# Context scores from un-normalised rows, a transposed gate, sums on GpSimd, and new instruction lists in a decoder block kernel

## The chip, the cores and the metric

One program runs on all 8 cores of a Trainium2 chip. Each core has 2 of the 16 batch entries and needs nothing from the others. The metric is the device time of the slowest core in microseconds (us). The engines of a core are PE (matrix products), DVE (VectorE), ACT (ScalarE), POOL (GpSimd) and SP (it only issues DMAs here). Each works through its own list in order, and semaphores tie the lists together.

## The reference

`x` is (16, 512, 256), the context `ctx` is (16, 64, 256). Three residual steps follow each other:

```
u0 = layernorm(x);  q, k, v = u0 @ W.T + b
x  = x + softmax(causal(q k.T / 16)) @ v
u1 = layernorm(x);  h = u1 @ ctx.T              # 64 columns
x  = x + (gelu(h) * h) @ ctx
u2 = layernorm(x) @ H                           # H: Hadamard 256 / 16
x  = x + round(clip(u2 / s)) * s @ ternary(W_ffn).T   # s = max|u2| / 7 of each row
```

The layer norms have no gain and no bias. In the second step all three weights are the context itself.

## The kernel before, in words

A core has B = 2 batches of NT = 4 tiles of 128 rows by C = 256 columns. Attention is done with each operand split in two f16 parts (hi and lo), of which three products are summed: `query` (three groups of products), `value`, `scores`, `prob_transposes` and `attend` on PE; the hi parts are written by ACT (`input_hi`, `query_hi`, `value_hi`, `prob_hi`), the lo parts by DVE (`input_lo`, `query_lo`, `value_lo`, `prob_lo`). `exps` on ACT needs the row maxima of `maxima` on DVE. `attended` (L738) adds the residual `xv` and writes `x2`.

What follows attention runs over five units, `UNITS` (L43): three pairs of tiles and two single tiles, `(0,0,2) (0,2,2) (1,0,2) (1,2,1) (1,3,1)`, numbered 0 to 4. For each unit:

- the cross step: `attended_stats` (DVE), `unit_rstd` (POOL, a power of -0.5), `shift` (L596, DVE) and `normalise` (L449 on ACT for units 0 to 2, L604 on DVE for 3 and 4) make normalised rows `xn1`; `normalised_transposes` (PE), `normalised_taken` (ACT, to `uT1`), `context_scores` (L1045, PE: the context is the stationary operand, twice side by side so that all 128 output rows are filled, and the rows of x come out as columns), `gelu` (ACT), `gated` (L747, DVE), `gated_context` (L1054, PE), `cross_attended` (L752, DVE) write `x3`.
- the last step: `crossed_stats`, `unit_rstd`, `halves` (L315 on POOL for units 0 to 2, L758 on DVE for 3 and 4: sum and difference of the two halves of a row, the first butterfly of the Hadamard product), `sums_transposes`, `sums_taken`, `hadamard`, `quant_floor` and `quant_scale` (L767, L775), `rounding`, `quant_transposes`, `quantised_taken`, `ternary`, then `ffn_taken` with `ffn_weighted` (units 0 and 1) or `ffn_scaled` (units 2 to 4), and `add_residual`.

The order on each engine is written out by hand at the end of its block: POOL L345 to L370, ACT L493 to L547, DVE L804 to L887, PE L1105 to L1170. SP issues all loads in one order (L262 to L275): `wk`, `wq`, the four halves of x with `wvT` between them, `late`, `wfT`, `ctxT`, `ctx`; the output of a unit goes out when `y_ready` of it is set. The ternary weights of the last step hang on `weights_abs` (L415, ACT, needs `wfT`), `ternary_sums` (PE), `ternary_scale` and `ternary_steps` (L668, DVE).

## Time and profile before

| | |
|---|---|
| runs | 72.86, 72.88, 73.95 us; median 72.88 |
| the profiled execution | 72.38 us; its slowest core (core 2) spans 70.6 us |
| spans of the eight cores | 69.6 to 70.6 us |
| mean granted clock of the cores | 0.925 (core 2), 0.924 (core 7), 0.965 to 0.979 (the others) |
| busy on core 2 | PE 61.5, weight loads 44.1, DVE 55.9, ACT 40.6, POOL 26.3 us |
| loads | 2.88 MB read, nearly all before 17.6 us; 1.05 MB written |

The profile shows one execution on its slowest core. What is outside the span (72.38 - 70.6 = 1.8 us) is launch and end. A busy PE is not PE at its peak, since matmuls overlap: how long one holds the next back is read from the distance of their starts. The slices of the page are 1.765 us each.

### The profile page before, as it was taken

The numbers are of one execution on the slowest core, as the hardware profiler recorded it, in microseconds if no ns is written. First come the engines' busy times: TensorE is split into PE (matmuls) and PEld (weight loads), VectorE is DVE, ScalarE is ACT, GpSimd is POOL, SyncE is SP. The second block draws the span as 40 slices with busy tenths as digits, with TensorE's granted clock in tenths as the row PEclk, the third lists the DMA queues.
The fourth block names the chain that finished last, engine by engine and source line by source line (L and its number), as shares of the span: only waits on it lengthen the run. The fifth ranks groups of instructions, "written<-read, shape, count | busy, mean of one in ns | idle before, by whom it ended". The sixth has DMA issues, their size and how long they took to land.

```text
span 70.6 us, 1261 instructions; the slowest of 8 cores (69.6 to 70.6 us)
## 1 busy us (share of the span) xinstructions
PE 61.5 (87%) x407; PEld 44.1 (63%) x407; DVE 55.9 (79%) x190; ACT 40.6 (57%) x91; POOL 26.3 (37%) x37
## 2 busy tenths in 40 slices
PE   3999999999989899999999999989999956596610
PEld 1338957338846646898599898778987834373100
DVE  4000785999997499999998999998999999978650
ACT  3302446418598397254888995771295847893400
POOL 3000160003294000009700308939809195397700
PEclk9999999999999999999999999999999999555555
DMA  0977099971000000000000000000000000400362
GB/s 0 209 181 230 13 202 326 179 254 42 9 5 0 0 0 0 5 0 0 0 9 0 0 0 0 0 0 0 0 0 0 9 0 5 149 0 0 149 223 74
DMA packets 2390, 4.01 MB, mean 57 GB/s; under 512 B 272, under 2 KB 656, under 8 KB 2384
## 3 DMA queue, kind: packets, MB, share of 16 engines
q1 hardware_dynamic: 2240, 3.87, 19.4%
q10 hardware_dynamic: 144, 0.07, 0.3%
q8 instruction: 3, 0.05, 0.3%
q14 instruction: 3, 0.02, 0.1%
HBM read 2.88 MB, written 1.05 MB: 56 GB/s over the span
## 4 chain that ended last, share of the span: by engine, by line
PE 59%; DVE 32%; issue 3%; ACT 2%
PE bank L895 39%; PE bank L902 9%; DVE st L562 4%; PE bank L950 3%; DVE sums L764 3%; PE bank L1019 2%; DVE x L744 2%; DVE amax L780 2%; DVE q_lo L698 2%; DVE x L755 2%; DVE xT_lo L692 2%; PE bank L1070 2%; ACT qT L482 1%; DVE gated_h L749 1%; PE bank L1041 1%
## 5 line engine op out<-in xcount | busy, mean ns | idle before, releaser
L304 POOL TENSOR_TENSOR rstd<-var,mhalf 128x2 f32<-128x2 f32 (+1 forms) x10 | 6.5, 652 | 20.3 <-DVE var L616 17.1
L562 DVE BATCH_NORM_STATS2 st<-x 128x6 f32<-128x512 f32 x10 | 7.0, 697 | 5.7 <-DMA x<-in_x 5.6
L902 PE MATMUL bank<-warm 128*128 128x512 bf16 x21 | 7.7, 495 | 1.2 <-DVE warm L566 1.2
L298 POOL TENSOR_TENSOR rstd<-var,mhalf 128x2 f32<-128x2 f32 x4 | 2.9, 713 | 15.6 <-DVE var L579 15.6
L895 PE MATMUL bank<-late_sb,uT 128*128 128x128 f32 x32 | 5.2, 304 | 0.7 <-ACT uT L468 0.6
L438 ACT ACTIVATE prob<-bank,ebias,exp_scale 128x128 f32<-128x128 f32 (+3 forms) x8 | 4.9, 618 | 1.5 <-DVE ebias L717 1.5
L895 PE MATMUL bank<-v_hi,pT_hi 128*128 128x256 f16 x20 | 5.5, 273 | 0.0
L895 PE MATMUL bank<-v_lo,pT_hi 128*128 128x256 f16 x20 | 5.5, 273 | 0.0
L895 PE MATMUL bank<-v_hi,pT_lo 128*128 128x256 f16 x20 | 5.5, 273 | 0.0
L895 PEld LDWEIGHTS bank<-late_sb,uT 128*128 128x128 f32 x32 | 4.4, 207 | 1.7 <-issue 1.7
L902 PEld LDWEIGHTS bank<-warm 128*128 128x128 bf16 x21 | 2.6, 129 | 3.9 <-issue 2.5
L320 POOL TENSOR_TENSOR sums<-x 128x256 f32<-128x256 f32 x6 | 4.3, 734 | 1.8 <-DVE x L755 1.8
L895 PE MATMUL bank<-xT_hi,q_hi 128*128 128x128 f16 (+3 forms) x16 | 4.7, 299 | 0.3 <-DVE v_lo L704 0.3
L312 POOL TENSOR_TENSOR xv<-x,late_sb 128x1024 f32<-128x1024 f32 x2 | 4.7, 2355 | 0.0
L895 PE MATMUL bank<-ternT,qT 128*128 128x256 f16 x16 | 3.5, 347 | 1.3 <-ACT qT L482 1.3
L895 PE MATMUL bank<-xT_hi,q_lo 128*128 128x128 f16 (+3 forms) x16 | 4.7, 299 | 0.0
L895 PE MATMUL bank<-xT_lo,q_hi 128*128 128x128 f16 (+3 forms) x16 | 4.7, 299 | 0.0
L468 ACT ACTIVATE uT<-bank 128x512 f32<-128x512 f32 (+1 forms) x5 | 2.6, 511 | 3.6 <-PE bank L1070 3.6
L895 PE MATMUL bank<-ctx_sb,gated_h 128*128 128x256 f32 x16 | 4.5, 391 | 0.2 <-DVE gated_h L749 0.2
L895 PE MATMUL bank<-uT,cT_sb 128*128 128x256 f32 (+1 forms) x20 | 4.3, 339 | 0.0
L476 ACT ACTIVATE rounded<-bank,rnd,qinv 128x256 f32<-128x256 f32 x8 | 4.2, 572 | 0.2 <-DVE qinv L783 0.2
L342 POOL TENSOR_TENSOR yout<-ytmp,x 128x512 f32<-128x512 f32 x3 | 3.9, 1308 | 0.7 <-DVE ytmp L794 0.5
(126 smaller groups left out, 170.5 us busy)
## 6 DMA issues: line engine op xcount, KB each, us to landing
x<-in_x SPq DMA_DIRECT2D x4, 256.0 KB, 5.2
out_y<-yout SPq DMA_DIRECT2D x3, 256.0 KB, 2.4
late_sb<-in_late SPq DMA_DIRECT2D x1, 320.0 KB, 6.3
wk_sb<-in_wk SPq DMA_DIRECT2D x1, 256.0 KB, 3.2
wq_sb<-in_wq SPq DMA_DIRECT2D x1, 256.0 KB, 4.1
wvT_sb<-in_wvT SPq DMA_DIRECT2D x1, 256.0 KB, 3.0
wfT_sb<-in_wffnT SPq DMA_DIRECT2D x1, 256.0 KB, 7.1
cT_sb<-in_ctxT SPq DMA_DIRECT2D x1, 256.0 KB, 7.5
```

The lines of the kernel that those rows point to most:

```text
L298: nc.gpsimd.tensor_tensor(rstd0[b][:, tiles], var0[b][:, tiles], mhalf[:, tiles], ALU.pow)\
L304: nc.gpsimd.tensor_tensor(rstd[k][u][:], var[k][u][:], mhalf[:, 0:UNITS[u][2]], ALU.pow)\
L312: nc.gpsimd.tensor_tensor(xv[b][:], xb[b][:], bv_sb.unsqueeze(1).broadcast_to([P, NT, C]), ALU.add)\
L320: nc.gpsimd.tensor_tensor(sums[b][:, span(u), j, :], x3[b][:, span(u), 0:P], x3[b][:, span(u), P:2 * P], op).then_inc(sums_ready[u], 1)
L342: nc.gpsimd.tensor_tensor(yout[b][:, span(u)], ytmp[b][:, span(u)], x3[b][:, span(u)], ALU.add)\
L438: nc.scalar.activation(prob[b][:, i, 0:w], score_bank(b, i)[:, 0:w], ACT.Exp, bias=ebias[b][:, i:i + 1], scale=exp_scale[:, 0:1], accum_ou ...
L468: nc.scalar.activation(uT2[u][:], place_b(u).rearrange("p (k t) -> p k t", k=KC), ACT.Copy)\
L476: nc.scalar.activation(rounded[u][:, j, :], place_a(u)[:, j * C:(j + 1) * C], ACT.Identity, bias=rnd[:, 0:1], scale=qinv[u][:, j:j + 1]).t ...
L562: return nc.vector.bn_stats(dst.rearrange("p i s -> p (i s)"), src[:, first:first + 2, :].rearrange("p i c -> p c i"))
L764: nc.vector.tensor_tensor(sums[b][:, span(u), j, :], x3[b][:, span(u), 0:P], x3[b][:, span(u), P:2 * P], op).then_inc(sums_ready[u], 1)
L895: ins = mm(out, a, b, start=(first and j == 0), stop=(last and j == len(pairs) - 1))
L902: mm(WF_BANK[:], warm[:, 0:P], warm[:], start=True, stop=True)
```

## The change

The cross step no longer normalises rows ahead of the product. The raw `x2` is transposed (`attended_transposes`), and the mean is taken out of the context: `centred` = ctx minus its mean over the 256 columns, made once from `context_sums` (two products on PE with ones) and `context_centred` (one DVE pass). `context_scores` has the rows of x as stationary operand and 64 columns of the centred context as moving one, so rows of x stay on partitions; `rstd` is then a scale for each partition in `gelu` and in `gated`, one instruction for each tile. The gate has to be transposed once (`gate_transposes`, `gated_taken`) ahead of `gated_context`, where a pair of tiles shares one transpose and is separated by a context that is padded with zeros (`ctx_sb` in two copies, two loads and two memsets). `shift`, `normalise` and `xn1` are gone. `halves` of units 3 and 4 is called on POOL. `input_with_bias` is called for half batches. `quant_scale` loses its last operations to `output_step`, called later. All four lists are in a new order; several helpers take one tile instead of several so that the lists can interleave them. In the order of ACT, `weights_abs` now comes ahead of `query_hi(0)`; in that of DVE, `ternary_steps` comes ahead of `value_lo(0, 1)`.

```diff
-        ctx_sb = sb("ctx_sb", [P, B, C], F32)
-        cT_sb = sb("cT_sb", [P, KC, B, 2, F], F32)
+        ctx_sb = sb("ctx_sb", [P, 2, B, C], F32)
+        cT_sb = sb("cT_sb", [P, KC, B * F], F32)
+        centred = sb("centred", [P, KC, B * F], F32)
...
-            sp.dma_start(cT_sb[:].rearrange("p k b t f -> p (k b t f)"), ctxT).then_inc(ld_cT, 16)
-            sp.dma_start(ctx_sb[0:F], ctx_kv).then_inc(ld_ctx, 16)
+            sp.dma_start(cT_sb[:].rearrange("p k f -> p (k f)"), ctxT).then_inc(ld_cT, 16)
+            sp.dma_start(ctx_sb[0:F, 0], ctx_kv).then_inc(ld_ctx, 16)
+            sp.dma_start(ctx_sb[F:2 * F, 1], ctx_kv).then_inc(ld_ctx, 16)
...                                                        # POOL, from its fourth call on
-            input_rstd(1, slice(0, NH), 3)
-            input_rstd(1, slice(NH, NT), 4)
-            input_with_bias(0)
+            input_rstd(1, slice(0, 2), 3)
+            input_rstd(1, slice(2, 4), 4)
+            input_with_bias(0, 0)
+            input_with_bias(0, 1)
+            input_with_bias(1, 0)
+            input_with_bias(1, 1)
+            ternary_weights()
             unit_rstd(1, 0)
-            input_with_bias(1)
             unit_rstd(1, 1)
             unit_rstd(1, 2)
-            ternary_weights()
-            halves(0)
             unit_rstd(1, 3)
             unit_rstd(1, 4)
+            halves(0)
             unit_rstd(2, 0)
             halves(1)
             unit_rstd(2, 1)
             halves(2)
+            halves(3)
+            halves(4)
             unit_rstd(2, 2)
+            unit_rstd(2, 3)
             ffn_weighted(0)
+            unit_rstd(2, 4)
             add_residual(0)
-            unit_rstd(2, 3)
-            unit_rstd(2, 4)
...                                                        # ACT
+            def attended_taken(u):
                 act.wait_ge(uT1_psum, u + 1)
                 nc.scalar.activation(uT1[u][:], place_a(u).rearrange("p (k t) -> p k t", k=KC), ACT.Copy)\
                     .then_inc(uT1_ready, 1)
             def gelu(u):
+                act.wait_ge(rstd_ready[1], u + 1)
                 act.wait_ge(h_psum, u + 1)
-                nc.scalar.activation(gel[u][:], place_b(u)[:, 0:UNITS[u][2] * P], ACT.Gelu, scale=root_of(u))\
-                    .then_inc(gelu_ready, 1)
+                for j in range(UNITS[u][2]):
+                    cols = slice(j * F, (j + 1) * F)
+                    ins = nc.scalar.activation(gel[u][:, cols], place_b(u)[:, cols], ACT.Gelu,
+                                               scale=rstd[1][u][:, j:j + 1])
+                ins.then_inc(gelu_ready, 1)
+            def gated_taken(u):
+                n = UNITS[u][2]
+                act.wait_ge(gT_psum, u + 1)
+                nc.scalar.activation(gT[u][0:n * F], place_a(u)[0:n * F, 0:P], ACT.Copy).then_inc(gT_ready, 1)
...
             value_weights_hi()
-            query_hi(0)
-            value_hi(0)
             weights_abs()
+            query_hi(0, 0)
+            query_hi(0, 1)
+            normalise_input(1, 0)
+            normalise_input(1, 1)
+            value_hi(0, 0)
...                                                        # DVE
+            def context_centred():
+                dve.wait_ge(ld_cT, 16)
+                dve.wait_ge(context_sum, 1)
+                dve.wait_ge(wf_psum, 1)
+                nc.vector.scalar_tensor_tensor(centred[:], SUM_PART.unsqueeze(1).broadcast_to([P, KC, B * F]), -1.0 / C,
+                                               cT_sb[:], ALU.mult, ALU.add).then_inc(centred_ready, 1)
             def gated(u):
                 dve.wait_ge(gelu_ready, u + 1)
-                nc.vector.scalar_tensor_tensor(gated_h[u][:], place_b(u)[:, 0:UNITS[u][2] * P], root_of(u), gel[u][:],
-                                               ALU.mult, ALU.mult).then_inc(g_ready, 1)
+                for j in range(UNITS[u][2]):
+                    cols = slice(j * F, (j + 1) * F)
+                    ins = nc.vector.scalar_tensor_tensor(gated_h[u][:, cols], place_b(u)[:, cols], rstd[1][u][:, j:j + 1],
+                                                         gel[u][:, cols], ALU.mult, ALU.mult)
+                ins.then_inc(g_ready, 1)
...
             query_scales()
+            m_low()
             input_hi(0, (1,))
             wv_scales()
-            m_low()
-            input_lo(0)
+            input_lo(0, 0)
+            input_lo(0, 1)
+            input_var(1, 0, slice(0, 2))
             value_weights_lo()
+            input_var(1, 1, slice(2, 4))
+            input_shift(1, slice(0, 2), 3)
+            query_lo(0, 0)
+            query_lo(0, 1)
+            input_shift(1, slice(2, 4), 4)
+            context_centred()
+            maximum(0, 0)
             ternary_scale()
+            value_lo(0, 0)
+            ternary_steps()
+            value_lo(0, 1)
...                                                        # DVE, the part from unit 0's gate on
+            attended(1, 2)
             gated(0)
             attended_stats(3)
+            attended(1, 3)
             gated(1)
             attended_stats(4)
+            cross_attended(0)
+            crossed_stats(0)
+            gated(2)
+            gated(3)
+            gated(4)
             cross_attended(1)
+            quant_floor(0)
             crossed_stats(1)
+            cross_attended(2)
             quant_scale(0)
             quant_floor(1)
+            output_step(0)
             cross_attended(3)
             cross_attended(4)
-            halves(3)
+            quant_scale(1)
+            crossed_stats(2)
+            crossed_stats(3)
+            output_step(1)
             quant_floor(2)
+            crossed_stats(4)
             quant_scale(2)
...                                                        # PE, from value on
+            value(0, 0)
+            context_sums()
             ternary_sums()
+            scores(0, 0)
+            value(0, 1)
             input_transposes(1, range(NT))
+            scores(0, 1)
+            scores(0, 2)
             query(1)
+            scores(0, 3)
...
+            attend(1, 2)
+            attend(1, 3)
+            gate_transposes(0)
+            attended_transposes(2)
+            attended_transposes(3)
             gated_context(0)
+            attended_transposes(4)
+            gate_transposes(1)
+            context_scores(2)
+            context_scores(3)
+            context_scores(4)
+            gated_context(1)
+            gate_transposes(2)
+            gate_transposes(3)
             sums_transposes(0)
+            gate_transposes(4)
+            gated_context(2)
             hadamard(0)
             sums_transposes(1)
+            gated_context(3)
+            gated_context(4)
             hadamard(1)
```

## Rows read from the trace of the kernel before

**Rows 1.** The page, part 2: PE's granted clock, tenths of full speed, 40 slices.

```profile
PEclk9999999999999999999999999999999999555555
```

**Rows 2.** Stretches: us, busy of PE, PEld, DVE, ACT, POOL, granted clock, DMA share, GB/s.

```profile
12.00:20.00 8.00, 7.61 (x56) 4.73 (x55) 7.86 (x22) 4.58 (x9) 1.81 (x3) 1.00 0.48 122
20.00:25.00 5.00, 4.70 (x31) 3.15 (x29) 3.48 (x13) 3.54 (x10) 1.88 (x1) 1.00 0.00 2
...
32.00:40.00 8.00, 8.00 (x68) 6.42 (x66) 7.63 (x28) 6.29 (x17) 2.79 (x3) 1.00 0.01 2
```

**Rows 3.** The chain of waits: start us, us, what.

```profile
38.32 0.44 PE bank L1041 x4
...
56.56 1.43 DVE sums L764 x2
...
60.59 0.42 DVE sums L764 x2
...
67.85 0.42 DVE yout L801
```

**Rows 4.** Groups by form: line, engine, operation, shapes, count | busy us, mean ns | idle before.

```profile
L600 DVE TENSOR_SCALAR shift<-st,rstd 128x1 f32<-128x1 f32 x6 | 1.0, 205 | 0.0
L608 DVE TENSOR_SCALAR xn<-x,mv,rstd 128x256 f32<-128x256 f32 x2 | 0.8, 404 | 0.0
L749 DVE SCALAR_TENSOR_TENSOR gated_h<-bank,gel 128x128 f32<-128x128 f32 x2 | 0.6, 286 | 0.0
L648 DVE SCALAR_TENSOR_TENSOR m_lo<-bank,wsc_m,m_hi 128x256 f16<-128x256 f32 x2 | 0.9, 476 | 0.0
```

**Rows 5.** PE in order of time: start us, us, line, shapes, count of records (two a float32 product).

```profile
7.35 0.95 PE L895 MATMUL bank<-early_sb,wk_sb 128*128 128x1 f32 x8
8.16 0.38 PE L902 MATMUL bank<-warm 128*128 128x512 bf16 x1
...
39.57 1.06 PE L895 MATMUL bank<-uT,cT_sb 128*128 128x256 f32 x4
40.47 0.60 PE L1019 MATMUL bank<-early_sb,prob 128*128 128x128 f32 x4
...
51.84 1.13 PE L895 MATMUL bank<-late_sb,uT 128*128 128x128 f32 x8
52.80 0.61 PE L895 MATMUL bank<-uT,cT_sb 128*128 128x128 f32 x4
```

**Rows 6.** ACT and SP in order of time, and a DMA group (KB, us to landing).

```profile
15.59 1.27 ACT L424 ACTIVATE q_hi<-bank,q_bias 128x512 f16<-128x512 f32 x2 [1.77 <-PE bank L895]
...
9.35 0.43 SPq L273 DMA_DIRECT2D wfT_sb<-in_wffnT  x1
...
wfT_sb<-in_wffnT SPq DMA_DIRECT2D x1, 256.0 KB, 7.1
```

**Rows 7.** The tile sums on DVE, 56.4 to 58.1 us: ns min/median/max, first and last start.

```profile
L764 DVE TENSOR_TENSOR sums<-x x2: 278/794/1309, 56.5 to 57.7; 128x128 f32<-128x128 f32 x2
```

**Rows 8.** POOL in order of time.

```profile
52.76 1.41 POOL L320 TENSOR_TENSOR sums<-x 128x256 f32<-128x256 f32 x2 [1.79 <-DVE x L755]
...
56.38 1.27 POOL L334 TENSOR_TENSOR ytmp<-yrow,wsb 128x512 f32<-128x512 f32 x1 [1.55 <-issue]
```

**Rows 9.** DVE in order of time, 52.8 to 64.5 us.

```profile
52.79 0.69 DVE L562 BATCH_NORM_STATS2 st<-x 128x6 f32<-128x512 f32 x1
...
53.59 0.14 DVE L616 TENSOR_SCALAR var<-st 128x1 f32<-128x1 f32 x1
...
54.41 0.69 DVE L780 TENSOR_REDUCE amax<-bank 128x2 f32<-128x512 f32 x1
...
55.82 0.74 DVE L755 TENSOR_TENSOR x<-bank,x 128x256 f32<-128x256 f32 x2
...
63.61 0.42 DVE L780 TENSOR_REDUCE amax<-bank 128x1 f32<-128x256 f32 x1 [0.34 <-PE bank L895]
...
64.32 0.16 DVE L783 RECIPROCAL qinv<-step 128x1 f32<-128x1 f32 x1
```

More of the change, by code:

```diff
@@ L993, in value, with scores @@
                         ins.then_inc(v_psum, 1)
[L995 removed]
+            def scores(b, i):
                 pe.wait_ge(ld_late, 16)
[L998 to L1013 removed]
@@ new lines, in scores, with prob_transposes @@
+                products(out[:, 0:w], pairs, last=False)
+                mm(out[:, rows], idh, msk, start=False, stop=True).then_inc(scores_psum, 1)
+            def prob_transposes(b, i):
+                pe.wait_ge(prob_ready, NT * b + i + 1)
+                for j in range(i + 1):
+                    ins = nc.tensor.transpose(score_bank(b, i)[:, j * P:(j + 1) * P],
+                                              prob[b][:, i, j * P:(j + 1) * P], idf)
+                ins.then_inc(pT_psum, 1)
@@ L1202 @@
         ctx = ctx_1024[own]
[L1204 removed]
+        ctxT = rows(np.transpose(ctx, (2, 0, 1)).reshape(C, per_core * F)).reshape(P, -1)
         maps.append({f"in_{name}": np.ascontiguousarray(a)
```

523 lines of the change are left out of this document (249 added, 274 removed).

## The prediction

> **What bounds the kernel now.** I read the stretches first, then the chain of waits, then the lists of single engines in order of time. Between 32 and 40 us PE is busy all the time and DVE 7.63 of 8 us; between 12 and 25 us PE idles for 0.39 + 0.30 us in all [rows 2]. So from the first products of the queries to the last of attention the kernel runs at PE's pace, with DVE close behind. After 52 us the chain of waits lies nearly always on DVE: its list is full, and each unit's end hangs on its place in that list. On that stretch stand two pieces for the sums and differences of units 3 and 4, 1.43 and 0.42 us [rows 3]. The first is mostly a wait: of its two instructions one took 278 ns and the other 1309 ns [rows 7], while POOL worked on a product from 56.38 to 57.65 us [rows 8]. The end is a latency: the scale of unit 4 is there at 64.48 us [rows 9], the last addition ends at 68.27 us [rows 3], and the store brings the span to 70.6. PE's clock is granted in full until 60 us and at half speed after it [rows 1].
>
> The two bounds change hands in the new order at one place, so I sum in two legs: PE up to the second Hadamard product of a pair, then DVE up to unit 4's scale, then the tail.
>
> **What PE gains and loses.** The score products of a pair were two of 256 columns at 0.90 us (39.57 to 40.47 [rows 5]). They become four with 64 columns, each with its own float32 weights. No row has 64 columns. From below: four products with 1 column and weights of their own took 0.81 us (7.35 to 8.16 [rows 5]), 0.20 each; from above: four with 128 columns took 0.96 (51.84 to 52.80 [rows 5]), 0.24 each. I take 0.22, and a pair costs 0.88: as much as before, between 0.81 and 0.96; the five units together move by -0.3 to +0.3 us. The gate's transposes are five at 0.11 us (four took 0.44 [rows 3]), +0.55. The context's column sums are two float32 products of 128 columns, 0.24 each as the upper end: +0.45. PE therefore has about 1.0 us more to do, and nothing is taken from it; the row transposes stay, with raw rows in place of normalised ones.
>
> **The early wait.** ACT now takes the absolute values of the FFN weights ahead of the high part of batch 0's queries. Those weights are issued at 9.35 us and land 7.1 us later, at 16.45 [rows 6]. The high parts, which began at 15.59 [rows 6], then begin only after a pass of 0.63 us (half of the 1.27 for two of this size), at 17.1, and end at 18.35; DVE's low part of the second ends about 0.7 later, at 19.05. PE has by then done half of the values, the context's sums and the ternary sums, and stands for some 0.7 us; a further 0.3 goes before batch 1's transposes, since ACT's normalising passes queue behind the same wait. Against it the low query weights are made earlier on DVE and save PE 0.5 us, and the 0.7 us that it idled before in this stretch [rows 2] are mostly covered by the finer interleaving. I followed the four lists by hand to the last score product of batch 1: it ends within 0.1 us of the time before, when what is moved past it is counted alike and the 0.45 of the context's sums is in. Ends for this leg: -0.9 us if nothing waits for the weights, +0.9 if the port below is met twice.
>
> **First leg, to the Hadamard product of unit 1.** It ended at 52.8 us (the start of the next group [rows 5]). In the new order the score products of unit 4 and the contexts of units 3 and 4 also come ahead of it: 0.45 + 2 x 0.45 = 1.35 us. The five gate transposes add 0.55; the context's sums 0.45. That makes 55.15; small idle pieces of before that vanish take off some 0.3: 54.9. The chain of one unit is no longer the limit there: statistics and power run beside transposes and scores, and the gate's transpose with its copy on ACT (about 0.29 us, by the 286 ns of a pass of that size [rows 4]) is covered by other units' products, except at unit 0. The two context loads and the second memset are covered (they are wanted after 45 us); ACT loses six normalising passes and is no bound.
>
> **Second leg, DVE to unit 4's scale.** DVE in the new list has by 55.4 us passed its additions of units 3 and 4; it cannot be earlier, as it is held at about 50 us by the gated context of unit 1 on PE. Before, it began those additions at 55.82 and reached the scale at 64.48 [rows 9], 8.66 us later. From this I take the additions, 0.66; both pairs of sums, 1.85 [rows 3], as they now run on POOL (two of 256 columns took 1.41 there [rows 8]; for 128 columns I take 0.5 each, between 0.2 and 0.7, off the path since DVE has 3 us of other work before it wants the result); and the idle 0.34 before the last maxima [rows 9]. I add unit 1's quantisation scale, which now comes behind them, 55.82 - 54.41 = 1.4, less the output step moved out, which is paid again lower: 1.3 in all, and unit 2's statistics, 53.73 - 52.79 = 0.9 [rows 9]. 8.66 - 0.66 - 1.85 - 0.34 + 1.3 + 0.9 = 8.0, so the scale comes at 63.4. The shifts (six at 205 ns) and two normalising passes (404 ns each [rows 4]) vanish from DVE too, 1.8 to 2.0 us; but they lie ahead of 50 us, where the new order leaves DVE waiting for PE, and I credit them with nothing beyond that. Centring the context costs one pass of 256 columns, 476 ns [rows 4], while DVE has room; gating one pair by two passes of 64 columns instead of one of 256 costs about the same (one pass of 128 is 286 ns [rows 4]; a pass of 64 between 0.15 and 0.29, I take 0.2).
>
> **Tail.** Before, 68.27 - 64.48 = 3.8 us. Now ACT rounds unit 4 without waiting behind unit 3's copy, 0.5 less, while unit 3's last addition (0.33) is put ahead of unit 4's: 3.6. The end is at 67.0 instead of 68.27, 1.3 us earlier. I take 1.2, for one short collision at the port.
>
> The profiled execution, 72.38 us with a span of 70.6, would come to 71.2; it stands 0.5 us under the median of the runs, and I carry the difference to the median: 72.88 - 1.2 = **71.7 us**.
>
> **A rule that bears on it.** The row first: DVE's sum with two operands in SBUF took 1309 ns instead of 278 while POOL was at work [rows 7, 8]. The Trainium skill (SBUF — State Buffer, Who interferes with whom) says that a DVE instruction with two SBUF inputs contends with a GpSimd one that reads SBUF, and that whoever issues first holds the shared pair for its whole instruction. The trace agrees with its 1.0 us. By that rule alone the sum above would lose more, as the second rival has it.
>
> **The rivals.**
> - More is gained (chance 0.27). On the other cores the FFN weights may land a microsecond earlier relative to their work, and both early stalls (0.7 + 0.3 us) vanish; PE is the bound behind them, so they come off the end: 71.7 - 1.0 = 70.7. For it: the weights' landing is set by loads, not by the list. Against it: core 2 is the slowest core and there they land at 16.45 [rows 6].
> - The port (0.15), the case on the other side. POOL adds the bias to x in four pieces now, from about 17.4 to 22.5 us, each of some 1.3 us (by the 1.27 of a 512-column pass [rows 8]), and DVE's two ternary steps, both with two SBUF inputs, come at 21 us, ahead of the values' low part, the maxima and the exps of batch 0. If each waits out one POOL instruction, DVE is 2 x 1.0 = 2.0 us late (1309 - 278 ns each [rows 7]); with the 0.5 us of slack there 1.5 reach PE: 71.7 + 1.5 = 73.2, slower than before. It decides where the two together cost over 1.7 us. Against it: in rows 7 only the first of two neighbours waited; the second started at once, with 278 ns, and then the price is 0.3 us.
> - PE all the way (0.13). Where PE stays the bound to 55 us and the interleaving recovers nothing, its 1.0 us more and the 0.7 of early stall eat the gain: 71.7 + 1.0 = 72.7.
> - The clock falls earlier (0.07). With PE idle in pieces between 55 and 60 us, the half clock [rows 1] may come some 4 us sooner; the products there, about 2 us of them, take twice as long, half of it in the shadow of DVE: 72.7.
>
> **How the numbers follow.** The forecast has 0.38. Its own range is 70.9 to 72.5, from the two ends of the early leg in part (0.8 either way). A measurement of this kernel can tell 2% from no change: faster means under 71.42, slower over 74.34. Faster: all of the first rival (0.27) and a third of the forecast (0.13), 0.40. Slower: the port with a late clock, or waits of the new order that I have followed wrongly, 0.10. Within 2%: 0.50. The range for 8 in 10 goes from 70.3 (the first rival with part of the spread) to 73.3 (the port).
>
> **What would show it.** Right: PE nearly without idle time from 19 to 55 us with one gap before the first scores, whose releaser is DVE's low part of the queries; the score products at 0.22 us apart; DVE full from 50 to 63.5 us with no sums on it; the reciprocal of unit 4 about 1 us earlier than 64.48. Wrong: the first scores starting before 18.5; ternary steps that last over 1 us each; a clock that falls before 58 us; DVE idle for more than 1 us behind 50 us, which would mean that PE, ACT or POOL's power of unit 4, queued behind the weighting of unit 0's output, has become the bound; PE's score products above 0.24 us.

## The result, and the profile after

| | before | after |
|---|---|---|
| runs in one comparison, us | median 72.88 of 5 | median 75.32 of 5 |
| ratio of the comparable runs | 1 | 1.0066, interval 1.0037 to 1.0095 |
| profiled execution, us | 72.38 | 73.25 |
| its slowest core, span | core 2, 70.6 | core 3, 71.4 |
| busy there: PE, DVE, ACT, POOL | 61.5, 55.9, 40.6, 26.3 | 60.9, 55.4, 38.5, 28.8 |

The median of 75.32 contains executions in which the chip gave some cores a lower clock; they are left out of the ratio, on both sides. So the change costs 0.7%, about 0.5 us: against the median of before, 72.88 us, that is 73.4. I had forecast a gain of 1.2 us, to 71.7.

The cores of an execution start their work at different moments, since their loads land at different moments. To compare kernels I use the start of a core's first query product as its zero and say "after the query start". On core 3 it is at 13.46 us, on core 2 of before at 12.47. Three moments tell nearly all of the time: the start of the last reciprocal (the scale of unit 4), the end of the last addition, and the end of the span. The first two are taken after the query start. The third, less the end of the last addition, is the last store.

| all eight cores | before | after |
|---|---|---|
| scale of unit 4 | 51.52 on six cores, 51.85 and 51.81 on cores 2 and 7 | 50.85 to 50.88 on cores 1, 3, 4, 5; 51.1 to 51.7 on 0, 2, 6, 7 |
| from there to the last addition's end | 3.54 on six, 3.95 on 2 and 7 | 3.91 to 4.58, median 4.36 |
| last store | 2.2 to 2.6, median 2.38 | 2.6 to 2.9, median 2.75 |

So the scale is earlier, as forecast, and the rest gives it back. From the cores of before at full clock to cores 1 and 3 to 5 after: scale -0.67; from the scale to the last addition +0.82 (4.36 - 3.54); last store +0.37. The sum is +0.52 us, or 0.7% of 72.9. (The 4.36 and the last store are medians of all eight cores. On cores 1, 3, 4 and 5 alone the stretch from the scale to the last addition took 4.03 to 4.36, so the agreement with the ratio is good to some 0.1 us and no better.)

The page's clock digits of core 3, then stretches of it (us, busy of PE, PEld, DVE, ACT, POOL, granted clock, DMA share, GB/s), against [rows 1, 2]:

```profile
PEclk9999999999999999999999999999999999995555
...
12.00:20.00 8.00, 7.60 (x53) 4.96 (x51) 7.70 (x26) 4.91 (x11) 3.37 (x4) 1.00 0.43 131
20.00:25.00 5.00, 4.73 (x38) 3.43 (x35) 5.00 (x7) 2.51 (x5) 4.37 (x4) 1.00 0.02 5
32.00:40.00 8.00, 7.53 (x66) 5.87 (x65) 7.70 (x27) 4.64 (x14) 0.56 (x1) 1.00 0.01 2
...
60.00:66.00 6.00, 2.94 (x21) 2.02 (x20) 4.66 (x22) 4.43 (x11) 5.50 (x5) 0.85 0.12 45
```

Between 20 and 25 us DVE is busy without a gap, with only 7 instructions where it had 13 in 3.48 us [rows 2]. Its list in order of time shows why, with POOL's beside it (start us, us, line, what):

```profile
20.52 0.68 DVE L698 SCALAR_TENSOR_TENSOR v_lo<-bank,v_hi 128x512 f16<-128x512 f32 x1
21.12 1.57 DVE L669 SCALAR_TENSOR_TENSOR tern_p<-wsb,wfT_sb 128x512 f32<-128x512 f32 x1
22.61 1.75 DVE L671 SCALAR_TENSOR_TENSOR tern_n<-wsb,wfT_sb 128x512 f32<-128x512 f32 x1
24.29 0.68 DVE L698 SCALAR_TENSOR_TENSOR v_lo<-bank,v_hi 128x512 f16<-128x512 f32 x1
...
18.41 5.40 POOL L306 TENSOR_TENSOR xv<-x,late_sb 128x512 f32<-128x512 f32 x4
```

The two ternary steps take 3.3 us while POOL adds the bias; in the kernel before, where POOL was idle beside them, each took 0.68. The busy digits hide a wait: a DVE instruction that stands at a port counts as busy.

The end of core 3 on PE and the first additions and the last scale on DVE, in order of time; the bracket is the idle time before and what ended it:

```profile
63.34 0.38 PE L1129 MATMUL bank<-late_sb,rounded 128*128 128x128 f16 x4 [1.49 <-ACT rounded L470]
64.59 1.01 PE L919 MATMUL bank<-ternT,qT 128*128 128x256 f16 x4 [0.87 <-ACT qT L476]
65.40 0.63 PE L1129 MATMUL bank<-late_sb,rounded 128*128 128x128 f16 x4
66.47 1.01 PE L919 MATMUL bank<-ternT,qT 128*128 128x256 f16 x4 [0.44 <-ACT qT L476]
...
55.74 0.74 DVE L758 TENSOR_TENSOR x<-bank,x 128x256 f32<-128x256 f32 x2
...
64.31 0.16 DVE L785 RECIPROCAL qinv<-step 128x1 f32<-128x1 f32 x1
...
67.92 0.75 DVE L806 TENSOR_TENSOR yout<-ytmp,x 128x256 f32<-128x256 f32 x2
```

PE stands for 1.49, 0.87 and 0.44 us. Its clock is at half, 1.2 GHz instead of 2.4, from about 64.3 us on (36 nines in the digits, 1.785 us each), and a group of ternary products takes 1.01 us.

### The profile page after: what moved, and what is told of

The parts are those of the page before. It is cut to its first block, busy times and chain, and to the rows that moved or that the text cites. A ratio compares the mean times of both kernels' runs of the same rounds, so it can differ in the third digit from the quotient of the medians.

```text
span 71.4 us, 1319 instructions; the slowest of 8 cores (70.4 to 71.4 us)
## 1 busy us (share of the span) xinstructions
PE 60.9 (85%) x428; PEld 45.2 (63%) x428; DVE 55.4 (78%) x183; ACT 38.5 (54%) x93; POOL 28.8 (40%) x43
## 4 chain that ended last, share of the span: by engine, by line
PE 44%; DVE 28%; ACT 10%; DMA 7%; issue 4%; SPq 1%; DVEq 0%; ACTq 0%
PE bank L919 35%; DMA wq_sb<-in_wq 7%; DVE q_lo L693 4%; DVE xT_lo L688 3%; PE bank L1066 3%; ACT qT L476 3%; ACT rounded L470 3%; DVE negmax L704 2%; DVE tern_n L671 2%; DVE tern_p L669 2%; PE bank L1107 2%; ACT yrow L484 2%; DVE xn L595 2%; DVE st L571 2%; DVE v_lo L698 2%
## 5 line engine op out<-in xcount | busy, mean ns | idle before, releaser
L314 POOL TENSOR_TENSOR sums<-x 128x256 f32<-128x256 f32 (+1 forms) x10 | 5.9, 619 | 1.4 <-DVE x L758 1.4
L306 POOL TENSOR_TENSOR xv<-x,late_sb 128x512 f32<-128x512 f32 x4 | 5.4, 1378 | 0.0
L919 PE MATMUL bank<-late_sb,uT 128*128 128x128 f32 x32 | 4.6, 280 | 0.1
L736 DVE SCALAR_TENSOR_TENSOR x<-bank,oscale,xv 128x256 f32<-128x256 f32 x8 | 3.8, 476 | 0.9 <-PE bank L919 0.9
L919 PE MATMUL bank<-ctx_sb,gT 128*128 128x256 f32 (+1 forms) x16 | 4.3, 394 | 0.0
L704 DVE TENSOR_REDUCE negmax<-bank 128x1 f32<-128x128 f32 (+3 forms) x8 | 3.8, 481 | 0.4 <-PE bank L1040 0.4
```

The lines of the kernel that those rows point to most:

```text
L306: nc.gpsimd.tensor_tensor(xv[b][:, tiles], xb[b][:, tiles], bv_sb.unsqueeze(1).broadcast_to([P, NH, C]), ALU.add).then_inc(xv_ready, 1)
L314: nc.gpsimd.tensor_tensor(sums[b][:, span(u), j, :], x3[b][:, span(u), 0:P], x3[b][:, span(u), P:2 * P], op).then_inc(sums_ready[u], 1)
L704: nc.vector.tensor_reduce(negmax[b][:, i:i + 1], score_bank(b, i)[:, 0:(i + 1) * P], AX.X, ALU.max, negate=True).then_inc(max_ready, 1)
L736: nc.vector.scalar_tensor_tensor(x2[b][:, i, :], score_bank(b, i)[:, 0:C], oscale[b][:, i:i + 1], xv[b][:, i, :], ALU.mult, ALU.add).then_ ...
L919: ins = mm(out, a, b, start=(first and j == 0), stop=(last and j == len(pairs) - 1))
```

## The experiments

The kernels e1 to e4 ran on one chip beside the same runs of the kernel before; so did e5, e7, e10 and e12 on a second chip, e8, e13 and e14 on a third, and e15 on a fourth. The changed kernel was not run again beside any of them. So a difference of half a per cent between two ratios of different groups is weak evidence, and what an edit did is read from the moments inside the kernel first. "Scale" and "end" are the two moments after the query start, on the cores of a kernel that agree (half of them or more). By the 2% that I count as a change only e10 differs from the kernel before (it is slower), e15 is unclear, and all others are the same; several intervals still exclude 1.

| kernel | ratio [95%] | scale | end | last store, median |
|---|---|---|---|---|
| before | 1 | 51.52 | 55.06 | 2.38 |
| after | 1.0066 [1.0037, 1.0095] | 50.85 | 54.9 to 55.9 | 2.75 |
| e1 ternary steps late | 0.996 [0.9921, 1.0] | 49.98 | 53.9 to 55.2 | 2.80 |
| e2 absolute values late | 1.0001 [0.997, 1.0033] | 50.85 | 54.9 to 55.5 | 2.70 |
| e3 zero products | 0.9988 [0.9956, 1.002] | 50.84 | 54.61 | 2.93 |
| e4 unit 1 on DVE | 1.0119 [1.0067, 1.0172] | 50.85 | 55.22 | 3.02 |
| e5 the edits of e1, e2, e3 | 0.9854 [0.9816, 0.9892] | 49.98 | 53.74 | 3.02 |
| e12 e5, sums on DVE | 0.9921 [0.9893, 0.9949] | 50.97 | 54.38 | 2.80 |
| e10 new cross step, old lists | 1.1202 [1.1158, 1.1246] | 59.6 to 60.8 | 63.4 to 64.7 | 2.39 |
| e7 before, sums on POOL | 0.9906 [0.9871, 0.9942] | 51.02 | 54.62 | 2.42 |
| e13 e7, powers ahead | 0.9874 [0.9842, 0.9906] | 49.99 | 53.54 | 3.29 |
| e14 e13, zero products | 0.9861 [0.9827, 0.9895] | 50.32 | 54.31 | 2.37 |
| e8 before, zero products | 0.9937 [0.9913, 0.9961] | 51.54 | 55.07 | 2.45 |
| e15 e13, one store less | 0.9773 [0.9688, 0.9859] | 49.98 | 53.54 | 2.31 |

**The port (e1).** In DVE's list of the changed kernel:

```diff
             value_lo(0, 0)
-            ternary_steps()
             value_lo(0, 1)
...
             exp_bias(0, 1)
+            ternary_steps()
             value_lo(1, 0)
```

> The changed kernel with DVE's two ternary steps moved from behind the first low values of batch 0 to behind the second exp bias of batch 0, when POOL no longer adds the bias to x. Port theory: each step lasts 0.68 us instead of 1.57 and 1.75; the low values that follow come 3.2 us earlier, the wait of PE for them (0.38 us) and most of its wait for the low queries of batch 1 (0.47 us) vanish, and the scale of unit 4 comes 0.6 to 0.9 us earlier: ratio to the kernel before about 0.995 to 1.0 instead of 1.007. Rival (PE is the bound throughout and has 1.0 us more work; the port costs nothing that PE feels): the steps shorten as said, the scale of unit 4 moves by less than 0.2 us, ratio 1.005 to 1.01.

Core 3, DVE in order of time:

```profile
26.17 0.68 DVE L669 SCALAR_TENSOR_TENSOR tern_p<-wsb,wfT_sb 128x512 f32<-128x512 f32 x1
26.77 0.68 DVE L671 SCALAR_TENSOR_TENSOR tern_n<-wsb,wfT_sb 128x512 f32<-128x512 f32 x1
```

Each step is back at 0.68, on all cores. On cores 0, 1, 3, 5 and 7 the scale of unit 4 comes 0.87 us earlier, and the first scores of batch 1 move by as much (18.52 after the query start instead of 19.4). So of the 1.96 us that DVE lost at the port, 0.87 reached the path. The ratio falls by 1.1%, which is 0.8 us, as the port theory expected. On cores 2, 4 and 6 the scale comes at 50.28, 50.89 and 50.62, because the FFN weights are late there. Core 4, the slowest of that execution:

```profile
16.34 0.63 ACT L414 ACTIVATE wf_abs<-wfT_sb 128x512 f32<-128x512 f32 x1 [2.59 <-DMA wfT_sb<-in_wffnT]
19.14 0.22 PE L919 MATMUL bank<-xT_hi,q_hi 128*128 128x128 f16 x1 [0.56 <-DVE q_lo L693]
```

Its first scores begin 6.84 us after the query start, where the five cores have 5.92 to 5.94, and its scale is late by the same 0.9.

The edit also takes the 0.68 us of each step to another place in the list, so the gain could be that of the place and not of the port. The cores of the changed kernel decide it. From the first scores of batch 0 to the scale of unit 4 every core of e1 took 44.03 to 44.06 us. In the changed kernel, with the steps in their first place, cores 0, 2, 6 and 7 took 44.04 or 44.05 as well; they lost only 0.37 to 1.02 us at the port. Cores 4 and 5 lost 1.78 and 1.71 and took 44.74 and 44.67, cores 1 and 3 lost 1.98 and 1.96 and took 44.95 and 44.92. So the place costs nothing, about 1.1 us of a loss is absorbed on the way, and what goes beyond it arrives in full.

**The early wait (e2).** In ACT's list:

```diff
-            weights_abs()
             query_hi(0, 0)
             query_hi(0, 1)
+            weights_abs()
```

> The changed kernel with ACT's absolute values of the FFN weights put behind the high queries of batch 0. Early-wait theory: on cores whose loads come late against their work (PE waits 0.8 us before the first scores for the low queries, on four of eight cores) that wait falls to under 0.3 us and the scale of unit 4 comes 0.3 to 0.8 us earlier. Rival (the slowest core is the one whose work starts latest, and there DVE's own list, not the wait, sets the low queries): on the cores that start last nothing moves, and the time of the kernel, set by the slowest, stays within 0.3%: ratio 1.003 to 1.009.

The first scores of batch 0 begin at 5.9 to 6.2 us on all cores, where the changed kernel had 5.93 on cores 1 and 3 and 7.68 on core 0. The wait was real on core 0 and its like. After, core 0, PE:

```profile
17.57 0.68 PE L919 MATMUL bank<-cT_sb,ones 128*128 128x128 f32 x4 [0.83 <-DMA cT_sb<-in_ctxT]
...
19.95 0.22 PE L919 MATMUL bank<-xT_hi,q_hi 128*128 128x128 f16 x1 [0.83 <-DVE q_lo L693]
```

On core 0, whose query work starts at 12.27 us, ACT's pass over the FFN weights begins 4.88 us after that start; on core 3, which starts at 13.46, it begins 3.14 us after, early enough for PE, and 5.93 us is also what DVE's own list allows in e2. In e2 the scale is at 50.84 to 50.95 us on all cores: unchanged where it was 50.85, and 0.2 to 0.9 us earlier than on cores 0, 2, 6 and 7 of the changed kernel. Both theories hold, each on its cores. It gains no more than that because both ternary steps then wait in full (1.58 and 1.75 us on core 1): a core of the changed kernel pays for the late weights or for the port, and hardly for both. The ratio is 1.0001 where the changed kernel had 1.0066. The slowest core of the changed kernel, core 3, had no such wait, and the two ratios come from different chips, so this 0.65% is not shown to be the work of the edit.

**The clock at the end (e3).** On PE, products of zeros that nobody reads, into a bank that is free: six behind `hadamard(4)`, four behind `quant_transposes(2)`, two behind `quant_transposes(4)`.

```diff
+            def warm_tail(n):
+                for _ in range(n):
+                    mm(bank(0, 3)[:], warm[:, 0:P], warm[:], start=True, stop=True)
```

> The changed kernel with 12 products of zeros (128x512, bf16) on PE in the gaps of its last 6 us, written to a bank that nobody reads any more. Clock theory: the granted clock stays at full speed to the end on most cores, the two last pairs of ternary products take 0.6 instead of 1.0 us each, and the end comes 0.5 to 0.9 us earlier: ratio 0.995 to 1.0. Rival (the tail is bound by ACT's list and the clock is an effect, not a cause): the clock stays up but the time from unit 4's scale to the last addition stays over 4.1 us; or the products stand in the way: ratio 1.005 to 1.01.

Core 3, PE, then the stretch 60 to 66 us:

```profile
61.44 1.46 PE L930 MATMUL bank<-warm 128*128 128x512 bf16 x6
63.09 0.38 PE L1133 MATMUL bank<-late_sb,rounded 128*128 128x128 f16 x4 [0.19 <-ACT rounded L470]
63.31 1.03 PE L930 MATMUL bank<-warm 128*128 128x512 bf16 x4
64.34 0.60 PE L919 MATMUL bank<-ternT,qT 128*128 128x256 f16 x4
...
60.00:66.00 6.00, 5.06 (x34) 2.77 (x34) 4.93 (x23) 4.93 (x11) 5.55 (x6) 1.00 0.13 45
```

The clock is granted in full (2.4 GHz) on every core in this stretch, where core 3 of the changed kernel had 0.85 and the others 0.70 to 1.00; the ternary products take 0.60 us instead of 1.01, and from the scale to the last addition it is 3.76 us instead of 4.36. The half clock (1.2 GHz) cost 0.60 us of the tail, as the clock theory expected. The last store is then 0.2 us longer, so 0.4 us of it are left at the end of the span.

**Unit 1's last step on DVE (e4).** My other theory for the tail was that ACT's pass for unit 1 holds up unit 2's rounding.

```diff
-            ffn_weighted(1)        # POOL
-            ffn_taken(1)           # ACT
+            ffn_scaled(1)          # DVE, before ffn_scaled(2)
```

> The changed kernel with the output of unit 1 scaled on DVE, in the 0.92 us in which it idles ahead of unit 2's, instead of by ACT and POOL. Order theory (ACT's evacuation of unit 1 stands ahead of the rounding of unit 2, for which PE waits 1.49 us): the rounding starts as soon as the scale is there, 0.3 us earlier, the wait of PE falls to about 1.2 us, the rounding of units 3 and 4 and the end come 0.3 to 0.4 us earlier: ratio 1.0 to 1.003. Rival (DVE is the bound of the tail too): its two further passes of 0.4 us each push the last additions back, and the end comes later by up to 0.3 us: ratio 1.007 to 1.011.

Core 0, PE, then DVE:

```profile
63.04 0.38 PE L1128 MATMUL bank<-late_sb,rounded 128*128 128x128 f16 x4 [1.27 <-ACT rounded L469]
...
64.56 2.79 DVE L797 SCALAR_TENSOR_TENSOR ytmp<-bank,qs,wsb 128x256 f32<-128x256 f32 x6
```

PE's wait goes from 1.49 to 1.27 us, and DVE then has six scaled passes in a row. The wait fell as far as the theory said, but the end does not come earlier: 4.37 or 4.38 us from the scale to the last addition on every core. So the theory of the end is wrong, and so is the rival, by which the two further passes would have pushed the end back. The ratio is above both expected ranges. Of the 0.5% against the changed kernel, 0.4% is the last store (3.02 instead of 2.75 us); the rest is within the interval.

**All three together (e5).** The edits of e1, e2 and e3 in one kernel.

> The changed kernel with the three edits together: ternary steps late, absolute values behind the high queries, 12 products of zeros in PE's last gaps. Every core's unit 4 scale is expected 49.98 us after its first query product (51.5 before, 50.85 to 51.7 in the changed kernel) and its last addition 3.76 us after that, 53.75 us against 55.06 before: the 1.3 us of the prediction. If port, early wait and tail add up as separate costs, the ratio to the kernel before is 0.980 to 0.988. Rival (they overlap, one hides the other): the last addition comes at 54.2 or later, ratio over 0.99.

The scale is at 49.98, the end at 53.74 on six cores: 1.3 us before the kernel before. The last store takes back 0.6 of it. Both the moments and the ratio are as expected. The median is 71.84, against 73.07 for the kernel before on the same chip: 1.5% less, about the gain that was forecast (1.2 of 72.88 us is 1.6%).

**The sums inside the new lists (e12).** From e5, `halves(3)` and `halves(4)` go from POOL back to DVE, behind its additions of the two units.

```diff
-            halves(3)              # POOL
-            halves(4)
+            halves(3)              # DVE, before quant_scale(1)
+            halves(4)
```

> The kernel of the three edits with the sums of units 3 and 4 back on DVE, ahead of unit 1's scale. Four instructions of 0.28 us with nothing on POOL to collide with are 1.1 us of DVE's list: the scale of unit 4 comes 0.9 to 1.1 us later than in the three-edit kernel; with one collision at the port like the one before, 1.9 to 2.1 us later. Rival (POOL is as late as DVE there and the move brought nothing): within 0.3 us.

The answer for the tile of the sums (ns min/median/max, first and last start):

```profile
L314 POOL TENSOR_TENSOR sums<-x x6: 722/724/729, 47.9 to 53.4; 128x256 f32<-128x256 f32 x6
L765 DVE TENSOR_TENSOR sums<-x x4: 280/285/286, 55.0 to 55.6; 128x128 f32<-128x128 f32 x4
```

All four run at full speed here, 0.89 us as a group, since POOL is idle then. Moving them is worth 0.99 us at the scale, 0.64 at the end and 0.7% of the time. The 1.85 us of [rows 3] are 1.0 more than these 0.89: that is the collision, and the new order is without it even with the sums on DVE.

**The new cross step without the new order (e10).** Raw rows, centred context, gate for each tile and its transposes, in the order of the old lists, with the gate's transposes where I judged them best; sums of units 3 and 4 on DVE as before.

```diff
+            attended_taken(1)      # ACT, and so for the others
+            gated_taken(0)
-            shift(0)               # DVE and ACT, and so for the others
-            normalise(0)
```

> The new cross step alone, in the lists of the kernel before: raw rows transposed, centred context, gate transposed at the place of the old gated context and its product one item later; sums of units 3 and 4 stay on DVE, POOL's bias pieces and the ternary steps stay where they were. If the cross step is worth what vanishes from DVE behind 40 us (shifts 0.5, two normalising passes 0.8 us) against PE's 1.0 us more, the scale of unit 4 comes 50.5 to 51.3 us after the first query product (51.5 before), ratio 0.99 to 1.0. Rival (its gate transpose and copy stand on the chain of each unit, which the old order gives no cover): the scale comes later than 51.6, ratio 1.003 to 1.02.

Core 0, the waits (us in total, times, longest), then PE:

```profile
DVE x L755 <- PE bank L918: 7.7, 3, 4.6
...
43.76 0.33 PE L1088 MATMUL bank<-early_sb,gated_h 128*128 128x128 f32 x1 [1.03 <-DVE gated_h L748]
```

12% slower, outside both expected ranges (the rival ended at 2%). In the old lists the gate of a unit has no other unit's work in front of it, and DVE waits for each gated context. This placing loses 8 us; another placing of the transposes, or a smaller change of the order, was not tried. So the run shows that the new cross step cannot be dropped into the old lists like this, and no more.

**The sums without the rest (e7, e13).** In the kernel before, `halves(3)` and `halves(4)` on POOL behind `unit_rstd(2, 2)` (e7); then also, on POOL:

```diff
             ffn_weighted(0)
-            add_residual(0)
             unit_rstd(2, 3)
             unit_rstd(2, 4)
+            add_residual(0)
```

> The kernel before with one part of the change, the sums of units 3 and 4 on POOL behind the power of unit 2. Prediction's term: DVE loses 1.85 us ahead of unit 4's scale. If that is real, the scale comes 1.0 to 1.8 us earlier than 51.5 us after the first query product, unless POOL's lists (weighting and addition of unit 0 now start later, and the powers of units 3 and 4 stand behind them) take it back: rival, the scale waits for unit 4's power on POOL and comes within 0.4 us of 51.5, ratio 0.995 to 1.005. In the first case the ratio is 0.978 to 0.99.

> The kernel before with two parts of the change, the sums of units 3 and 4 on POOL and, on POOL, unit 0's addition put behind the powers of units 3 and 4. In the run of the sums alone DVE waited 1.23 us for the power of unit 3, which stood behind that addition. If the sums' whole term was lost there, that wait vanishes, the scale of unit 4 comes 49.8 to 50.0 us after the first query product (51.02 with the sums alone, 51.52 before), ratio 0.972 to 0.985. Rival (POOL's additions, now later, or the transposes of the sums become the bound): the scale comes at 50.0 but the last addition later than 54.0, ratio 0.985 to 0.992.

DVE's first reciprocal for the floor of unit 3, e7 on core 1, then e13 on core 7:

```profile
61.93 0.16 DVE L773 RECIPROCAL std<-rstd 128x1 f32<-128x1 f32 x1 [1.23 <-POOL rstd L304]
```

```profile
60.69 0.17 DVE L773 RECIPROCAL std<-rstd 128x1 f32<-128x1 f32 x1
```

In e7 the scale gains 0.5 us, between what theory and rival gave, and DVE stands 1.23 us for POOL's power, which is behind the addition of unit 0. With that addition moved back the wait is gone and the scale is at 49.99, as early as in e5, with three calls moved in the old kernel. The end is 53.54, 1.5 us before the kernel before. The ratio, 0.9874, is above the expected 0.972 to 0.985 all the same: the last store has grown from 2.42 to 3.29 us.

**Zero products in the old lists (e8, e14).** Three behind `hadamard(2)`, four behind `ternary(1)`, two behind `hadamard(4)`, two behind `ternary(2)`, three behind `quant_transposes(3)`, in the kernel before (e8) and in e13 (e14).

```diff
             ternary(1)
+            warm_tail(4)
```

> The kernel before with 14 products of zeros on PE in its last gaps. Two of its eight cores were at half clock from 60 us on and took 55.8 us from the first query product to the last addition, the other six 55.06. If the profiled core 2 was slowest because of its clock, all eight now take 55.0 to 55.2, and the ratio is 0.993 to 0.998. Rival (the slowest core is the one whose loads come last, whatever its clock): the half clock vanishes and the ratio stays 0.998 to 1.003.

> The same with 14 products of zeros on PE in its last gaps. If the half clock costs this order what it cost the kernel before on two cores (0.4 us of tail), all cores end 3.5 us after unit 4's scale with the clock at full speed, ratio 0.002 to 0.006 under the kernel without them. Rival (products in the way, or the clock was up on most cores anyway): same or slower by up to 0.3%.

In e8 all cores end at 55.07: the 0.7 us of cores 2 and 7 vanish and nothing else changes. That is worth 0.6%. In e14 they had nothing to give: without them, in e13, the clock falls only at 65.6 to 68.6 us, on every core behind the last addition. Here the products are in the way, with the scale 0.3 and the end 0.8 us later than in e13. Core 7, PE:

```profile
60.35 1.03 PE L906 MATMUL bank<-warm 128*128 128x512 bf16 x4
61.22 0.38 PE L1074 MATMUL bank<-early_sb,sums 128*128 128x128 f32 x2
...
62.16 0.68 PE L895 MATMUL bank<-late_sb,uT 128*128 128x128 f32 x4 [0.34 <-ACT uT L470]
```

Yet the ratio is that of e13, which left 0.8 us to explain: the last store is 2.37 instead of 3.29 us.

**The last store (e15).** Between kernels the last part of the span differs by 1 us. On the slowest cores I read how long before the last addition POOL's addition of unit 2 ends, whose store is 256 KB:

| slowest core of | before | e7 | e14 | after | e5 | e13 |
|---|---|---|---|---|---|---|
| unit 2 done ahead of the last, us | 1.56 | 1.22 | 1.23 | 0.81 | 0.61 | 0.28 |
| last store, us | 2.33 | 2.28 | 2.25 | 2.73 | 2.94 | 3.21 |
| of it, until SP issues the store of unit 4 | 0.0 | 0.0 | 0.0 | 0.1 | 0.3 | 0.6 |

The last kernel is e13 without the store of unit 2, so its output lacks two tiles and it is of use only for this question.

```diff
-            for u in range(NU):
+            for u in (0, 1, 3, 4):
```

> The kernel of e13_sums_and_powers without the store of unit 2's output (256 KB of the 1.05 MB; all the arithmetic stays). From the end of the last addition to the end of the span it took 2.2 to 2.6 us in the kernel before, 2.6 to 2.9 in the changed kernel and 3.2 to 3.9 in e13. Theory: the last store shares the DMA engines with those issued just ahead of it; in e13 unit 2's addition ends 0.28 us before the last one, in the kernel before 1.56 us. Without that store the last part should be 2.3 to 2.6 us, the last addition still end 53.54 us after the first query product, and the time fall by 0.7 to 1.0 us against e13: a ratio near 0.975. Rival: the last store is longer for another reason (the clock, the number of stores issued, POOL at work beside it, the later start); then it stays at 3.2 and the ratio at 0.987.

One us at a time, clock, DMA share and GB/s last: e13 on core 7, then e15 on core 6.

```profile
67.00:68.00 1.00, 0.00 (x0) 0.00 (x0) 0.00 (x0) 0.00 (x0) 0.00 (x0) 1.00 0.52 197
68.00:69.00 1.00, 0.00 (x0) 0.00 (x0) 0.00 (x0) 0.00 (x0) 0.00 (x0) 0.80 0.97 324
```

```profile
67.00:68.00 1.00, 0.00 (x0) 0.00 (x0) 0.04 (x1) 0.00 (x0) 0.00 (x0) 0.50 0.41 136
68.00:69.00 1.00, 0.00 (x0) 0.00 (x0) 0.00 (x0) 0.00 (x0) 0.00 (x0) 0.50 0.32 108
```

The last addition stays at 53.54, and the store takes 2.3 to 2.4 us on all cores instead of 3.2 to 3.9. The ratio, 0.9773, is the expected one, though its interval touches that of e13. In e13 the DMA engines are 97% busy between 68 and 69 us.

But the edit removes two things. SP issues the stores in the order of the units, one after another. Its groups of issues for the output, e13 on core 7 and e15 on core 6 (ns min/median/max, first and last start):

```profile
L280 SPq DMA_DIRECT2D out_y<-yout x5: 332/353/447, 62.7 to 67.5; - x5
L280 SPq DMA_DIRECT2D out_y<-yout x4: 332/350/432, 62.8 to 67.1; - x4
```

In e13 the last addition ends at 66.89 us, but unit 2's rows are there only at 66.61; unit 3's, done at 65.49, wait in SP's list behind them, and unit 4's store is issued at 67.5, 0.6 us after its rows are there. In e15 it is issued at once. So of the 0.9 us that e15 gives back, 0.6 is the order in which SP issues. The other 0.3 to 0.4 comes behind the issue (2.6 us to the end of the span in e13 on this core, 2.2 in e15). That fits stores in flight together that share the DMA engines, 97% busy in the one and 32% in the other between 68 and 69 us. A kernel whose last units finish closer together pays for both. Issuing unit 3's store ahead of unit 2's was not tried.

## Why the prediction was wrong, point by point

The forecast put the last addition at 67.0 us, 54.53 after the query start of core 2 (67.0 - 12.47); on core 3 it is at 55.21, 0.68 later.

From the forecast of -1.27 us to the +0.52 of all cores it is 1.8 us. Of these, 0.74 is the base (I summed against a core at half clock), 0.60 the half clock in the new tail, 0.37 the last store and 0.08 the scale. So the step that failed in the number is the tail: it has no term for the clock, on either side of the comparison (0.74 + 0.60 = 1.34 of the 1.8 us), and nothing behind it stands for the last store. The step that failed in the mechanism is the port, for which I had taken 0.1 us. It cost 0.87, and the scale still came within 0.1 us of the sum only by luck: on the cores that paid for the port, the early wait of about as much, which the sum contained, did not occur.

- **Score products**: right. Eight with 64 columns took 1.73 us on PE (from the start of their group to the start of the next), 0.216 each against the 0.22 taken:

```profile
42.45 1.90 PE L919 MATMUL bank<-centred,uT 128*128 128x64 f32 x16
44.18 0.27 PE L919 MATMUL bank<-v_hi,pT_hi 128*128 128x256 f16 x1
```

- **The early wait**: the place was right and the core was wrong. ACT began the high part at 17.13 us (17.1 foreseen) and DVE's low part released the scores, but what I summed, 0.7 + 0.3 us of standing PE, is true of the cores on which the FFN weights land late after the query start. I had argued from core 2, which starts at 12.47, with the weights there at 16.45, 4.0 us after. The case that I had summed is core 4 of e1, with the weights 4.04 us after the start and no port: its last reciprocal ends 51.05 us after the start, and the forecast was 50.9 (63.4 - 12.47). The slowest core of the changed kernel has the weights 3.14 us after its start, and there the first scores are 0.2 us later than before. That is the condition of my first rival, but the port stood in the place of its gain:

```profile
16.60 0.63 ACT L414 ACTIVATE wf_abs<-wfT_sb 128x512 f32<-128x512 f32 x1 [1.79 <-DMA wfT_sb<-in_wffnT]
17.13 1.25 ACT L419 ACTIVATE q_hi<-bank,q_bias 128x512 f16<-128x512 f32 x2
```

- **The port**: this is the first step, in order of time, that failed. I had priced it in a rival at 2 x 1.0 us if both steps wait, and given that little weight because in [rows 7] only the first of two neighbours had waited. Here both waited on cores 1, 3, 4 and 5 (0.9 + 1.07 us on core 3), and one on the other four, where the steps came later and POOL's four pieces were done, at 22.0 to 22.4 us, before the second could wait. The price of 1.0 each was right; 0.87 us reached the scale (e1). Steps of over 1 us each were also one of my signs of being wrong. The rule of the Trainium skill (SBUF — State Buffer, Who interferes with whom), that whoever issues first holds the pair for its whole instruction, fits: POOL's queue had a next piece ready each time. In [rows 7] it was the other way round at the second sum: POOL's next addition came just after it and waited itself, with 1.40 us for the usual 1.27. POOL, kernel before, core 2:

```profile
57.72 1.40 POOL L342 TENSOR_TENSOR yout<-ytmp,x 128x512 f32<-128x512 f32 x1
```

  So a neighbour is not safe because another ran free once; each hand-over is decided anew. This rival also came nearest in time, 73.2 us, though its 1.5 us at PE were 0.87 (I had counted on 0.5 us of slack, and e1 shows 1.1) and the rest came from the tail and the store.
- **First leg**: summed to 54.9 us, 42.4 after the query start. The next group began 42.8 after it (56.27 - 13.46), with the 0.87 of the port in it. Without the port the sum would have been 0.5 too long for this core, on which the early wait did not occur.
- **Second leg**: right. I had summed 8.0 us from the end of the additions of units 3 and 4, at 55.4; it ran from 56.48 (55.74 + 0.74) to 64.47, 8.0 us, without a gap on DVE. After the query start that is 43.0 for 42.9 summed, and 51.0 for 50.9. The sums took 1.70 us on POOL, off the path (four of 0.43, where I took 0.5).

```profile
56.23 1.70 POOL L314 TENSOR_TENSOR sums<-x 128x128 f32<-128x128 f32 x4 [0.69 <-DVE x L758]
```

- **Tail**: mis-sized, 3.6 foreseen, 4.2 measured from the end of the last reciprocal (64.47 to 68.67). The 0.6 is the half clock: in e3, at full clock, the same stretch is 3.6. I had taken 3.8 from a core that was already at half clock from 60 us and did not ask what the others did: six had 3.54, as their clock fell only at 65.6 us or later. After the change PE idles 1.49 us ahead of unit 2's transposes, and all eight go to half clock between 62 and 66 us. I had a rival on the clock, but placed it before 60 us.
- **The base**: core 2 stood for the kernel before, at 51.85 and 3.95. The others had 51.52 and 3.54, so 0.7 us of the gain that I summed against core 2 was only to be had on two cores of eight. e8 shows that size: 0.6% for their clock alone.
- **The last store**: no term of mine. It is 0.37 us longer. SP issues it 0.1 us after the rows are there, so nearly all of that lies behind the issue. The stores of unit 2 and of unit 3 are both issued closer ahead of it than before (0.8 and 0.3 us ahead of the last addition's end, for 1.1 and 0.7 on six cores of before). That sharing with them is the cause is shown in e13 for unit 2's store (e15) and only likely here; which of the two stores it is stays open.
- **The sums**: 1.85 us credited; alone they gave 0.5 (e7), with the powers ahead 1.5 (e13), inside the repaired new lists 0.99 at the scale (e12).

The forecast of -1.27 us on core 2 turns into the +0.8 of the two spans as follows: +0.68 up to the last addition (0.6 clock, 0.1 scale, with the port and the unneeded early wait nearly cancelling), +0.99 because core 3 starts later than core 2 did, +0.40 last store. The start is not the change's doing, since the kernel before with zero products (e8) has a core that starts at 13.35 as well; the ratio, which averages it out, keeps 0.5 us.

What stays open: what sets the start of the query work, 11.9 to 13.5 us over cores and executions of all kernels; and whether the new cross step, in a well placed order, brings anything over e13. e5 and e13 have the same scale, 49.98 and 49.99, and their intervals overlap, so nothing here shows a gain from raw rows and the transposed gate.

## What to carry to other kernels

Sum a change against a core that is at full clock and starts last, and carry the sum through to the end of the last store: work that ends closer together is written out more slowly, and a store waits behind every store that is issued ahead of it. Before a DVE instruction with two SBUF inputs is moved, look at what POOL has queued, not at what it has in hand, since every instruction of the queue can take one of DVE's. Try the one part of a large change that the profile says is on the chain by itself first: here two calls on another engine and one call moved back gave as much as the whole of it with its faults mended (0.9874 and 0.9854, with intervals that overlap).

## What the runs showed of the hardware

- Two DVE steps with two SBUF inputs against a POOL queue of four additions: 1.57 and 1.75 us instead of 0.68 each, counted as busy; the four additions took 5.40 us instead of 4.96 (e1). Both lose, DVE more.
- The granted clock falls after PE's idle pieces at the end: on core 3 of the changed kernel at 64.3 us, in the second of two stops of 1.49 and 0.87 us, with two groups of ternary products then at 1.01 instead of 0.60 us. On the others, with the same two stops, it fell at 62.4 to 66.0 us, on core 2 already in the first. Twelve to fourteen products of zeros in the gaps kept it full up to 67.8 us or later (e3, e8), but in a fuller list they delayed real work by 0.3 us at the scale (e14).
- The span ends 2.3 us after the last addition when the store of 256 KB ahead of the last one is left out, and 3.2 to 3.9 us after it when it is there and its rows were ready 0.3 us before (e13, e15). Of the difference 0.6 us is SP, whose issues take 0.33 to 0.45 us each and keep their order.
- A loss of DVE at the port shows at the end only beyond 1.1 us here: 0.37 to 1.02 us lost cost nothing, 1.71 to 1.98 cost 0.6 to 0.9 (changed kernel against e1).
- A float32 product with 64 columns and weights of its own takes 0.216 us of PE, between the 0.20 with one column and the 0.24 with 128 [rows 5].
